# Three reorderings at the ends of a local attention layer, on VectorE, GpSimd and TensorE

**Profile.** The page is one execution under the profiler, slowest core; times in us unless marked ns, Lnnn a source line. Parts: engine busy times, 40 slices in busy tenths (PEclk is TensorE's granted clock), DMA queues, the critical chain, the costliest instruction groups (busy, mean ns, idle before and its releaser), DMA issues.

```text
span 3169.7 us, 76747 instructions
## 1 busy us (share of the span) xinstructions
PE 2992.1 (94%) x31034; PEld 2616.3 (83%) x31034; DVE 2204.6 (70%) x3496; ACT 1726.9 (54%) x2719; POOL 1309.4 (41%) x1665
## 2 busy tenths in 40 slices
PE   7867969999999999999999999999999999999999
PEld 6646858888988888988888988879888889888889
DVE  6685757776577776677775677775677765777765
ACT  4565545555555555555555555555555555555554
POOL 1022344544344544254443344453345443445440
PEclk9998989999999999999999999999999999999999
DMA  3100010001110002110002200012100011100011
GB/s 136 41 1 6 17 52 21 20 19 53 56 49 20 19 22 61 46 50 20 19 20 75 61 21 20 19 41 61 55 21 19 20 53 55 49 20 19 22 35 51
DMA packets 84410, 115.80 MB, mean 37 GB/s; under 512 B 12876, under 2 KB 70746, under 8 KB 80730
## 3 DMA queue, kind: packets, MB, share of 16 engines
q1 hardware_dynamic: 71130, 67.98, 7.1%
q10 hardware_dynamic: 12928, 42.91, 5.3%
HBM read 55.93 MB, written 4.19 MB: 19 GB/s over the span
## 4 chain that ended last, share of the span: by engine, by line
PE 56%; DVE 16%; issue 6%; ACT 4%; POOL 3%; SPq 1%; DMA 1%; DVEq 0%; ACTq 0%; POOLq 0%
PE pair L1905 11%; DVE top L1461 7%; PE pair L2010 4%; PE pair L2012 4%; PE pair L2011 4%; DVE probs L1464 3%; DVE sums L1450 3%; PE pair L1962 3%; ACT probs L1719 3%; PE pair L1889 3%; PE pair L1891 3%; PE pair L1890 3%; PE pair L1946 3%; PE small L1911 3%; PE small L1913 3%
## 5 line engine op out<-in xcount | busy, mean ns | idle before, releaser
L1308 POOL TENSOR_TENSOR rot<-rot,sin_part 128x1024 f32<-128x1024 f32 x186 | 443.3, 2383 | 445.1 <-DVE rot L1435 445.1
L1719 ACT ACTIVATE probs<-probs 128x1024 f32<-128x1024 f32 x192 | 203.3, 1059 | 320.2 <-DVE probs L1464 320.2
L1315 POOL TENSOR_TENSOR rot<-rot,inverse 128x1024 f32<-128x1024 f32 x192 | 365.9, 1906 | 21.3 <-POOL rot L1308 0.4
L2010 PE MATMUL pair<-x_hi,w_hi 128*114 128x256 f32 (+1 forms) x1152 | 330.4, 287 | 4.7 <-DVE x_lo L1584 4.7
L2012 PE MATMUL pair<-x_hi,w_lo 128*114 128x256 f32 (+1 forms) x1152 | 324.9, 282 | 0.0
L2011 PE MATMUL pair<-x_lo,w_hi 128*114 128x256 f32 (+1 forms) x1152 | 323.9, 281 | 0.0
L1889 PE MATMUL pair<-wqkv_hi,x_hi 128*128 128x512 f32 x720 | 300.2, 417 | 2.4 <-DVE x_lo L1491 2.4
L1891 PE MATMUL pair<-wqkv_hi,x_lo 128*128 128x512 f32 x720 | 283.5, 394 | 0.0
L1890 PE MATMUL pair<-wqkv_lo,x_hi 128*128 128x512 f32 x720 | 281.6, 391 | 0.0
L1670 ACT ACTIVATE work<-pair 128x1024 f32<-128x1024 f32 x186 | 189.3, 1018 | 166.2 <-PE pair L1891 165.9
L1461 DVE TENSOR_REDUCE top<-pair 128x8 f32<-128x1024 f32 x192 | 234.1, 1219 | 54.6 <-PE pair L1947 54.6
(11 more groups left out here) (264 smaller groups left out, 9079.6 us busy)
## 6 DMA issues: line engine op xcount, KB each, us to landing
V<-V ACTq DMA_DIRECT2D x96, 260.0 KB, 2.9
probs<-in_attn_w SPq DMA_DIRECT2D x30, 512.0 KB, 3.5
fw<-in_ffn_w ACTq DMA_DIRECT2D x6, 2140.0 KB, 9.2
xs<-stream SPq DMA_DIRECT2D x192, 64.0 KB
xs<-stream SPq DMA_DIRECT2D x192, 63.5 KB
attn_rest<-in_attn_w SPq DMA_DIRECT2D x6, 1152.0 KB, 5.3
layer_tables<-in_rope SPq DMA_DIRECT2D x6, 1024.0 KB, 5.8
bit_raw<-in_bit_w SPq DMA_DIRECT2D x3, 1024.0 KB, 6.9
```

The lines of the kernel that those rows point to most:

```text
L1308: pool.tensor_tensor(rot[i][:], rot[i][:], sin_part[i][:], ALU.add).then_inc(rotated[i][seq], 1)
L1315: pool.tensor_tensor(rot[i][:], rot[i][:], inv.to_broadcast([P, HEADS, HD]), ALU.mult)\
L2010: mm(out, w1_hi[:, c, at:at + n], x_hi[:, c, :, :], start=(c == 0), stop=False)
```

**Timings so far.**

| what | value |
|---|---|
| median of 3 runs | 3170.23 us (3169.7 to 3172.63) |
| the profiled execution's own time | 3171.47 us |
| its span | 3169.7 us |
| granted TensorE clock, mean | 0.988 |
| TensorE matmul busy | 2992.1 us, 94% |
| VectorE busy | 2204.6 us, 70% |
| ScalarE busy | 1726.9 us, 54% |
| GpSimd busy | 1309.4 us, 41% |

**Computes.**

```python
for i in range(DEPTH):                                   # DEPTH = 6
    x = attn_layer(shift_tokens(x), Wqkv[i], q_scale[i], k_scale[i], Wo[i]) + x
    x = ffn_layer(shift_tokens(x), ln_g[i], ln_b[i], W1[i], b1[i], W2[i], b2[i]) + x

def attn_layer(x, Wqkv, qs, ksc, Wo):                    # 16 heads of 64, window 64
    q, k, v = split(x @ Wqkv)                            # per head
    q, k = l2norm(q) * qs, l2norm(k) * ksc
    q = q * cos * scale + rotate_half(q) * sin * scale
    k = k * cos * inv + rotate_half(k) * sin * inv
    return local_attention(q, k, v) @ Wo

def ffn_layer(x, g, bln, W1, b1, W2, b2):
    xn = layernorm(x) * g + bln
    a, gate = split(xn @ W1 + b1)
    return a * gelu(gate) @ W2 + b2
```

**Patch.** The last item's rotated keys are added by VectorE right after their cosine product, and GpSimd leaves that addition out. GpSimd waits for the split of the low rows (`xnT_split`) after each piece of W1; the split happens once, so the wait acts after the first piece. In the first item's step, TensorE turns the following item's queries ahead of the second half of the value products, where before it came behind; the other items keep their order.

```diff
--- before.py
+++ after.py
@@ -1333,7 +1333,7 @@
 
             def run_layer(layer, final):
                 layer_tiles = (layer * TILES + 1)
-                def rotate_tile(t, before, adds_first_keys=True):
+                def rotate_tile(t, before, vector_adds=None):
                     this = (before + 1)
                     norms_before = (before * NORM_OPS)
                     norms = (this * NORM_OPS)
@@ -1344,13 +1344,15 @@
                         scale_by_norms(0, seq, this, norms)
                         pool.wait_ge(seeded[1][seq], this)
                         refine_norms(1, seq, norms_before)
-                        if seq or adds_first_keys:
+                        if seq != vector_adds:
                             add_rotated(1, seq, this)
                         scale_by_norms(1, seq, this, norms)
 
-                rotate_tile(0, layer_tiles, adds_first_keys=False)
-                for t in range(1, TILES):
+
+                rotate_tile(0, layer_tiles, vector_adds=0)
+                for t in range(1, TILES - 1):
                     rotate_tile(t, layer_tiles + t)
+                rotate_tile(TILES - 1, layer_tiles + TILES - 1, vector_adds=SEQS - 1)
 
                 def inverse_stds(before, this):
                     for seq in range(SEQS):
@@ -1367,6 +1369,8 @@
                         lo, raw, hi = [part.rearrange("p (c s n) -> p c s n", c=KC, s=2)[:, :, :, f * FS:min(FF, f * FS + 2 * FS)]
                                        for part in (w1_lo_cols[:, :], fw[:, 0:W1_COLS], w1_hi_cols[:, :].bitcast(F32))]
                         pool.tensor_tensor(lo, raw, hi, ALU.subtract).then_inc(w1_lo_done, 1)
+
+                        pool.wait_ge(xnT_split, this)
 
                     inverse_stds(this, second)
                     lead = 4 * DIM
@@ -1435,7 +1439,7 @@
                 dve.tensor_tensor(rot[i][:], product, cos.to_broadcast([P, HEADS, HD]), ALU.mult)\
                     .then_inc(cos_done[i][item.seq], 1)
 
-            def add_first_keys(item):
+            def add_keys(item):
 
                 dve.wait_ge(cos_done[1][item.seq], item.this)
                 dve.tensor_tensor(rot[1][:], rot[1][:], sin_part[1][:], ALU.add).then_inc(rotated[1][item.seq], 1)
@@ -1547,7 +1551,7 @@
 
                 def start(first, second):
                     times_cos(1, first, None, pairs[2])
-                    add_first_keys(first)
+                    add_keys(first)
 
                 def step(previous, item, following, second):
                     last = item.before if item.seq == 0 else item.this
@@ -1569,6 +1573,8 @@
                         times_sin(1, following, item)
                         sum_squares(1, following)
                         times_cos(1, following, item)
+                    if following and not second:
+                        add_keys(following)
                     if not following:
                         second_tile = (layer_tiles + 1)
                         statistics(second_tile, (layer_tiles + 2))
@@ -2064,12 +2070,14 @@
                             pe.wait_ge(attn_added[seq], item.before)
                         pe.wait_ge(wo_lo_done, layer + 1)
                         output(previous, 0, 2)
+                    if not previous:
+                        pe.wait_ge(cos_done[1][following.seq], following.this)
+                        turn_q(following)
                     pe.wait_ge(probsT_copied[1][seq], this)
                     values(item, 1).then_inc(o_ready[1][seq], 1)
-                    if following:
+                    if previous:
                         pe.wait_ge(cos_done[1][following.seq], following.this)
                         turn_q(following)
-                    if previous:
                         output(previous, 1, 2)
                     pe.wait_ge(o_normed[seq], this)
                     turn(1, values_sum.rearrange("p h d -> p (h d)"), oT_ready[seq])
```

**After the run.** The kernel needs nearly the same time, 0.26% more.

The change makes the kernel slower: 3179.86 us (median of 12 runs, 3176.76 to 3181.75) against 3171.43 us (12 runs, 3169.26 to 3172.90), a ratio of 1.0026, 95% interval 1.0017 to 1.0035. The prediction was 3167.2 us.

What follows compares the result with a forecast made beforehand. TensorE, busy 94% of the span, was taken to bound the kernel; 10 us gained at the layers' ends less 7 us lost at their starts gave net 3 us: 3167.2 us, between 3161.5 and 3171.5.

Steps and rivals of the forecast that it cites:

- The loss at the layer's start: Start of each local layer: the queries' turn, put first, makes value products and normalisation 1.2 us later, 7 us over six.
- The low rows' split: End of each local layer: with the pause, the split beside W1's split on GpSimd falls from 2.46 to 0.69 us.
- The prediction's two waits and the slack between them: Layer's end: TensorE's waits of 0.48 and 0.74 us vanish; another 0.24 us goes between turn and first hidden chunk.
- the two gains at the layer's end: Last keys' 0.3 us plus the low rows' gain: about 1.7 us per layer, 10 us in all.
- The keys' addition: Layer's end: key transposes could start about 1.4 us sooner, but the output projection needs `oT_lo`, leaving about 0.3 us.
- The way to slower that the prediction named: VectorE's second-tile statistics end too late to pass on the low rows' gain; 7 us loss alone, 3177 us; slower: chance 0.08.

**Why the prediction was wrong.**

Main cause: turning the first item's queries ahead of the second value products makes the value products, and VectorE's normalisation behind them, 1.39 us late in each of the six layers, and in two of the six TensorE's granted clock then falls as well. With that reordering alone the kernel took 3181.57 us against 3171.80 us, 9.8 us more (1.0033, interval 1.0021 to 1.0046). With the other two parts alone it took 3168.41 us, 3.4 us less, a gain whose interval (0.9984 to 1.0001) just reaches none. The prediction had 7 us lost and 10 us gained, 3 us faster in all; the loss was larger and the gain much smaller. (The two measured differences make 6.4 us, the whole change 8.4 us; the intervals allow that, for that of the first alone reaches from 6.7 to 14.6 us.)

- **The loss at the layer's start: right mechanism, too small.** The prediction said that the turn must wait for the keys' cosine product, which VectorE ends 0.3 us after the value products could start, so that the turn doesn't fill the wait. The trace after shows that: the turn waits 1.48 us for the cosine product, where the value products had waited 1.11 us, and the value products start 1.02 us after the turn, where 0.85 was assumed. That makes 1.39 us per layer, and the traces show it in all six, in the whole change and with the turn alone: from the first item's first value product to its first reciprocal pass 6.13 or 6.14 us instead of 4.73 to 4.75. That is 8.3 us, not 7.
- **The clock was left out.** TensorE now waits twice close together, 1.48 us for the cosine product and 1.76 us for the normalisation. In two of the six layers its granted clock then went from 2.4 to 1.2 GHz for a short while, and the next item came another 1.6 us later. That is 3.2 us in the profiled execution which no term of the sum had. With the turn alone, six times 1.39 us and 3.2 us behind the two falls make 11.5 us of a span that was 9.5 us longer in all; the first layer's value products began 2.2 us earlier there than before (453.44 against 455.63), by what ran ahead of the layers.
- **The low rows' split: right.** It fell from 2.46 to 0.69 us in all six layers. With the pause alone the kernel took 3162.51 us, 9.3 us less than before (0.9971, 0.9961 to 0.9982). The prediction's two waits and the slack between them, 1.46 us per layer or 8.8 us, were the right size: by the traces four of the six layers' ends gained 1.49 to 1.52 us. The other two gained 2.07 us. Those are the two where the granted clock had fallen in the trace of the kernel before (0.83 on average over 10 us), and with the pause it didn't: another term of the clock, about 1.1 us in all, that the sum didn't have.
- **The step that failed: the two gains at the layer's end were added up as if the keys' earliness had no other effect.** Turning the last keys sooner lets ScalarE copy them and then W1's high part sooner, and so GpSimd starts W1's first piece sooner: 0.12 us ahead of the second normalisation of rows instead of 1.6 us behind it (before: 765.17 against 763.58). The normalisation took 2.14 us instead of 0.41 us in all six layers, it ended only when the piece had, and TensorE waited 1.1 us for it. So, by the traces, four layers' ends gained 0.41 to 0.45 us and the two with the fall before 1.0 us, 3.7 us in all, and not 1.7 us each. Making GpSimd wait for that normalisation before W1's first piece, with all else of these two parts kept, took the kernel to 3161.53 us, 10.3 us less than before (0.9968, 0.9957 to 0.9979): the 10 us that were forecast. At the three ends that had a fall neither in this trace nor before, the gain was 1.59 to 1.75 us.
- **The keys' addition: right that little is left of it.** The key transposes lost their wait of 1.84 us, but the projection behind them now waits 1.50 us for `oT_lo`. With the collision removed, both parts together (3161.53 us) and the pause alone (3162.51 us) can't be told apart. On top of the pause the addition has no measurable use here, and its side effect cost about 6 us: 3168.41 us with it and the pause, 3162.51 us with the pause alone.
- **The way to slower that the prediction named isn't what happened.** It was VectorE's statistics of the second tile being late, so that the 7 us lost would stand alone; in the kernel with the pause alone the end still gained 10.1 us over the six layers by the traces. That its 3177 us came near the measured 3179.86 us is luck.

The runs show that the order of the two instructions makes the stall of the normalisation. That it is one of two engines on a shared way into SBUF is argued from their starts and ends; no run tests it by itself. The Trainium skill's page "SBUF — State Buffer", section "SBUF: two separate sides", says that VectorE and GpSimd share one pair of ports as an exclusive lock, held for a whole instruction by whoever starts first; on VectorE's side this goes for instructions in a two-port mode or, against a GpSimd instruction that reads SBUF, with two inputs in SBUF. The trace agrees in the times: the normalisation, started 0.12 us behind GpSimd's piece of 2.11 us, ended 0.15 us after it. Which of the two forms it is, no run here shows.

What stays open: why the clock falls in two layers and not in the other four, at whose starts TensorE waits the same 1.48 and 1.76 us. And no kernel ran with the keys' addition alone.

**What to carry to other kernels.**

Before moving work into a wait, compare the end of what the moved work needs with the end of what the wait is for: here the cosine product ended 0.3 us after the wait was over, so the wait only grew, from 1.11 to 1.48 us, with the moved work still to come behind it. When an engine off the critical path gets its input sooner, look at what it will now run beside: a pause that had been worth 9.3 us gave 3.4 us, because another part of the change pulled the same GpSimd work forward onto another VectorE instruction; with one explicit wait that ordered the two, the same parts gave 10.3 us.

**What the runs showed of the hardware.**

A VectorE `tensor_scalar` on one 128x256 f32 tile in SBUF, with two scalars per partition, took 2.14 us instead of 0.41 us when it started 0.12 us after a GpSimd subtraction of 2.11 us. The VectorE reductions and subtractions that read PSUM kept their 1.22 us beside the same pieces of W1.

TensorE's granted clock fell in two layers of six after two waits of 1.48 and 1.76 us with the eight transposes and the value products between them, and not after waits of 1.11 and 0.74 us at the same place in the kernel before; a fall cost 1.6 us. In the kernel before it fell at two of the six layers' ends, after waits of 1.82 or 1.83 us and 0.44 or 0.48 us; those two ends gained about 0.57 us more than the others (2.07 against 1.49 to 1.52 us) in the trace with the pause alone, which has no fall there.
